# Causal mask of the row-maximum scores: from TensorE's mask matmuls to a fused mask and maximum on VectorE

## What was changed

The score matmuls stay, the mask matmuls behind them go. On DVE the one maximum per bank becomes one instruction per head: it adds the mask (bf16, from SBUF) to the scores in PSUM, multiplies by -1, writes the product as bf16 to a scratch tile `masked`, and leaves the minimum, which is the negated masked maximum, in `nmax`. A semaphore increment (`settle`) stands ahead of each bank's instructions in looped steps. `ones`, used only while the constants are prepared, now lies in a slot of `prob`.

```diff
-        ones = sb("ones", [P, T])
+        ones = prob[:, T_BANKS - 1, :]
...
+        masked = sb("masked", [P, 3, T], BF16)
...
                 dve.wait_ge(s_full, S_BANKS * b + n + 1)
-                dve.tensor_reduce(nmax[:, qt, h:h + nh], S[n % 3][:, 0:nh * w].rearrange("p (h w) -> p h w", h=nh),
-                                  AX.X, ALU.max, negate=True).then_inc(s_max, 1)
+                settle(dve, b)
+                for i in range(nh):
+                    last = dve.tensor_tensor_reduce(
+                        masked[:, n % 3, w * i:w * i + w], S[n % 3][:, w * i:w * i + w],
+                        cstb[:, CB_S + 4 * P - w:CB_S + 4 * P], -1.0, 3e38, ALU.add, ALU.min,
+                        nmax[:, qt, h + i:h + i + 1])
+                last.then_inc(s_max, 1)
...
                     h = h0 + i
-                    pe.matmul(S[n % 3][:, w * i:w * i + w], QQ[par][:, h // 2, P * qt:P * qt + P],
-                              KS[h % 2][:, 0:w], start=True, stop=True)
-                    last = pe.matmul(S[n % 3][:, w * i + P * qt:w * i + w], identb,
-                                     cstb[:, CB_S + 3 * P:CB_S + 4 * P], start=False, stop=True,
-                                     skip_group_check=True)
+                    last = pe.matmul(S[n % 3][:, w * i:w * i + w], QQ[par][:, h // 2, P * qt:P * qt + P],
+                                     KS[h % 2][:, 0:w], start=True, stop=True)
                 last.then_inc(s_full, 1)
```

## What the kernel has to compute

```python
att = jnp.einsum('bhqd,bkd->bhqk', q, k) / jnp.sqrt(jnp.float32(D))
causal = jnp.tril(jnp.ones((T, T), dtype=bool))
att = jnp.where(causal[None, None], att, jnp.float32(-jnp.inf))
att = jax.nn.softmax(att, axis=-1)
out = jnp.einsum('bhqk,bkd->bhqd', att, v)
```

## The kernel as it stood

| what | value |
|---|---|
| time, median of 3 runs (lowest to highest) | 1259.72 us (1257.32 to 1261.06) |
| span of the profiled execution, which is its own time | 1257.5 us |
| PE busy | 1056.7 us (84%) |
| PEld busy | 817.8 us (65%) |
| DVE busy | 809.5 us (64%) |
| ACT busy | 470.5 us (37%) |
| POOL busy | 439.7 us (35%) |
| the chain that ended last, by engine | PE 61%, DVE 15%, issue 13%, POOL 6% |
| maxima over `S` (L865) | 352 instructions, 208.3 us on DVE |
| mask matmuls (L1318) | 512 instructions, 118.2 us on PE, overlapping with others |

### Profiler output for the unedited kernel

The page is one execution under the profiler, slowest core; times in us unless marked ns, Lnnn a source line. Parts: engine busy times, 40 slices in busy tenths (PEclk is TensorE's granted clock), DMA queues, the critical chain, the costliest instruction groups (busy, mean ns, idle before and its releaser), DMA issues.

```text
span 1257.5 us, 24922 instructions
## 1 busy us (share of the span) xinstructions
PE 1056.7 (84%) x6849; PEld 817.8 (65%) x6903; DVE 809.5 (64%) x1734; ACT 470.5 (37%) x884; POOL 439.7 (35%) x420
## 2 busy tenths in 40 slices
PE   3779798797897978979883389898989898999995
PEld 1446565564655645556552279797979797988995
DVE  5967666675666766678325266767666666666663
ACT  1024434343343443434450134343434343443442
POOL 4120202204123041220222454646564646446442
PEclk9779989898898998989996599898989898999998
DMA  6230120211202112021001232323232323321221
GB/s 222 51 132 23 28 60 3 51 34 24 66 4 51 35 25 63 4 51 35 20 18 34 86 92 40 97 34 96 39 92 42 92 38 69 64 41 30 36 35 15
DMA packets 51417, 65.03 MB, mean 52 GB/s; under 512 B 10593, under 2 KB 40099, under 8 KB 51093
## 3 DMA queue, kind: packets, MB, share of 16 engines
q1 hardware_dynamic: 35364, 46.30, 12.2%
q0 software_dynamic: 15984, 17.86, 8.8%
HBM read 33.91 MB, written 18.02 MB: 41 GB/s over the span
## 4 chain that ended last, share of the span: by engine, by line
PE 61%; DVE 15%; issue 13%; POOL 6%; DMA 2%; ACT 2%; SPq 1%; DVEq 1%; ACTq 0%; POOLq 0%
PE S L1515 15%; PE PV L1537 9%; PE S L1537 8%; PE T L1256 5%; PE S L1316 4%; PE PV L1367 4%; DVE nmax L865 4%; PE T L1333 4%; POOL expert_lists L517 3%; PE M L1391 3%; PE M L1256 3%; POOL qraw L498 2%; PE T L1346 2%; DVE qraw L809 2%; DVE hTs L1231 2%
## 5 line engine op out<-in xcount | busy, mean ns | idle before, releaser
L657 ACT ACTIVATE prob<-T 128x512 f32<-128x512 f32 x320 | 188.9, 597 | 289.6 <-PE T L1333 288.6
L865 DVE TENSOR_REDUCE nmax<-S 128x1 f32<-128x384 f32 (+3 forms) x352 | 208.3, 636 | 82.2 <-PE S L1318 80.9
L1515 PE MATMUL S<-W,xgT 128*128 x852 | 217.2, 404 | 2.0 <-DVE xgT L1190 1.8
L1316 PE MATMUL S<-KS,Q 128*128 128x384 f32 (+3 forms) x512 | 166.3, 387 | 56.0 <-DVE nmax L865 33.9
L749 ACT ACTIVATE hTs<-hT 128x512 fp32r<-128x512 f32 x142 | 88.7, 624 | 299.6 <-DVE hT L1218 299.6
L1333 PE MATMUL T<-Q,K 128*128 128x384 f32 (+3 forms) x512 | 189.8, 440 | 9.2 <-DMA Q<-mT 9.2
L1218 DVE TENSOR_TENSOR hT<-T,biasT 128x512 f32<-128x512 f32 x142 | 91.5, 686 | 137.9 <-PE T L1256 137.9
L1515 PEld LDWEIGHTS S<-W,xgT 128*128 128x128 f32 x852 | 156.4, 190 | 36.2 <-issue 4.9
L587 POOL DMA_INDIRECT out<-yrow,slot_now x71 | 119.7, 1686 | 153.9 <-DVE yrow L1208 140.8
L1316 PEld LDWEIGHTS S<-KS,Q 128*128 128x128 f32 x512 | 104.6, 207 | 67.9 <-DVE nmax L865 41.4
L1537 PE MATMUL PV<-W,hTs 128*128 x864 | 123.5, 304 | 28.0 <-DVE hTs L1231 28.0
(11 more groups left out here) (157 smaller groups left out, 1455.6 us busy)
## 6 DMA issues: line engine op xcount, KB each, us to landing
raw<-in_L_ffn_W SPq DMA_DIRECT2D x16, 1024.0 KB, 5.3
Q<-qhi SPq DMA_DIRECT2D x128, 64.0 KB, 2.0
xres<-in_L_attn_x SPq DMA_DIRECT2D x8, 512.0 KB, 4.6
Q<-qlo SPq DMA_DIRECT2D x64, 64.0 KB, 2.0
out<-xres SPq DMA_DIRECT2D x8, 512.0 KB, 2.9
xn_rows<-xh SPq DMA_DIRECT2D x8, 512.0 KB, 2.9
xg<-xn_rows,tok_now POOLq DMA_INDIRECT x71, 2.8
out<-yrow,slot_now POOLq DMA_INDIRECT x71
```

Of the source, the lines that this page charges most:

```text
L657: act.activation(prob[:, k, :], TT[k % 2][:, :], ACT.Exp).then_inc(exps, 1)
L865: dve.tensor_reduce(nmax[:, qt, h:h + nh], S[n % 3][:, 0:nh * w].rearrange("p (h w) -> p h w", h=nh), AX.X, ALU.max, negate=True).then_inc ...
L1316: pe.matmul(S[n % 3][:, w * i:w * i + w], QQ[par][:, h // 2, P * qt:P * qt + P], KS[h % 2][:, 0:w], start=True, stop=True)
L1515: last = pe.matmul(S[c][:, :], xgT[par][rows][:, P * k:P * k + P], Wf[:, bass.ds(2 * WE * half + WE * part + F * k + 512 * c, 512)], start ...
```

## Forecast, written ahead of the run

The prediction took VectorE to become the bound of the score-bank stretch once its added work exceeded its idle time. Some 2 us in each of seven overlapped batches and about 5 us in the first made about 18 us: 1278 us, range 1242 to 1315.

## On the chip

The kernel now needs 0.7% more time.

The changed kernel takes 1268.45 us (median of 4 runs, 1267.13 to 1271.65) against 1260.39 us before (4 runs, 1257.32 to 1262.54). The ratio is 1.007, 95% interval 1.0051 to 1.0089: slower by 0.7%, some 8 us.

The account below looks back on a forecast made before the run.

Parts of the forecast that it names:

- some 2 us more in each of seven overlapped batches: Attention: time expected to be added per overlapped batch, with VectorE becoming the bound of the score-bank stretch.
- 5 us in the first: First batch, whose scores have no softmax beside them: about 5 us more time expected.
- about 8 us of VectorE work per batch: Attention maxima: VectorE's expected added work per batch, from longer maxima plus delivery of each instruction's own maximum.
- 2.9 us for the columns and 64 starts: Attention maxima per batch: 64 fused instructions take 30.9 us where 44 maxima took 28.0 us.
- half of 10.6 us for delivering 64 maxima: Fused instructions each deliver their own maximum: at 166 ns, 64 cost 10.6 us per batch; half was taken.
- the fused form runs at the rate of the plain maximum: Attention maxima: assumed rate of the fused instructions, 684 ns for 512 elements and 550 ns for 384.
- VectorE's idle time would absorb the work first: Score-bank stretch of 37.5 us: about 8 us of added work set against VectorE's 7.0 us idle.
- TensorE's saving: Attention scores: removing 64 mask matmuls per batch, at 0.04 to 0.09 us each, saves TensorE 2.6 to 5.8 us.
- that case, faster, near 1235 us: Free delivery, 2.9 us fits VectorE's idle time, TensorE returns about 4 us in each of seven batches; faster: chance 0.33.

## Looking back

### Why the direction was right and the size too large

The forecast was slower, because VectorE would gain more work than it could hide in its idle time: some 2 us more in each of seven overlapped batches and 5 us in the first, 18 us in all (by its own terms 19), so 1278 us in a range of 1242 to 1315 us. The kernel became slower, by 8 us in place of 18. In the profiled execution the seven batches (the stretch from the first batch's last maximum to the last batch's) took 5.1 us longer, 0.7 us each, and the first batch 2.0 us.

**The main cause is VectorE's added work, and it was forecast.** With the fused instructions in and the mask matmuls left in place the kernel took 1277.6 us against 1260.7 us. There VectorE's busy time over the seven overlapped batches rose by 18.3 us (372.64 to 390.90 us), its idle time stayed almost as it was (161.4 against 162.7 us), and the batches took 17.0 us longer. TensorE's relief does not make up for it: with only the mask matmuls taken out the kernel took 1246.7 us, 13.9 us less, and beside the fused instructions their removal was worth 9.3 us (1277.6 to 1268.3 us).

**What VectorE's work consists of.** Over the seven batches, 9.1 us is the number of instructions: plain maxima, one per head, 64 per batch in place of 44, with all else as before, brought VectorE from 372.64 to 381.75 us. Another 3.5 us is the semaphore increment ahead of each bank. The remaining 5.7 us of the 18.3 us is left for the fused operation itself, by difference; single executions scatter by up to 2 us, so this part is the least certain. In the first batch, which has no increments, 44 plain maxima kept VectorE busy for 24.7 us, 64 plain ones took 26.1 us, and 64 fused ones kept it busy for 26.7 us.

The kernel's time does not divide in the same way. The per-head plain maxima alone made it 3.6 us slower (0.6 to 7 us) and the increments alone 3.4 us (2 to 8 us), which leaves some 10 of the 16.9 us (give or take 5) for the fused operation or for the three acting together. Which of these it is stays open.

**The step that was mis-sized: about 8 us of VectorE work per batch.** It was made of 2.9 us for the columns and 64 starts, and of half of 10.6 us for delivering 64 maxima at the price of a small instruction. Measured, it was 2.2 us per overlapped batch (15.5 us over seven in the changed kernel, 17.3 us in a second execution of it) and 2.0 us in the first. That the fused form runs at the rate of the plain maximum was right (687 against 684 ns for 512 elements). The 2.9 us were added up from durations; the number of instructions by itself measured 1.2 to 1.3 us per batch. The 5.3 us for delivery is not there: the accumulator read is an instruction of its own, 83 ns long, but the next fused instruction starts together with it, and fused instructions of 128 columns start 0.21 us apart although each lasts 0.29 us. Durations do not add where neighbours overlap.

**A second step was wrong in the other direction: that VectorE's idle time would absorb the work first.** The forecast set the 8 us against the 7.0 us in which VectorE was idle in one stretch of 37.5 us. That stretch holds 34 of a batch's 44 maxima; over a whole batch VectorE is idle for 23 us on average. Little of it was a reserve. With the fused instructions and all mask matmuls VectorE got 18.3 us more work over seven batches, its idle time went from 162.7 to 161.4 us, and the stretch grew by 17.0 us. With the increments alone, 3.5 us of work made the stretch 3.8 us longer. With plain maxima per head, 9.1 us of work made it 6.7 us longer in the profiled execution, which was the longest of ten; the kernel's median time grew by only 3.6 us, so there a good part may have been absorbed. The two engines wait for each other in turns: in the kernel before VectorE waits 80.9 us for score banks, and TensorE's matmul and load queues wait 30.7 and 36.2 us for maxima, so work of either is on the path at some time.

**That the direction came out right is in part luck.** The two errors work against each other. With VectorE's work at its measured 2.2 us per batch, the forecast's own reckoning would have hidden all of it in the 7.0 us of idle time and left TensorE's saving to show; it named that case, faster, near 1235 us. The kernel is slower because most of a small cost was exposed and TensorE's saving did not cover it, not because a large cost overran the idle time.

**TensorE's saving** was put at 2.6 to 5.8 us per batch in work. With only the mask matmuls taken out, PE's busy time over the seven batches fell by 24.8 us (462.85 to 438.10 us), 3.5 us per batch, and beside the fused instructions by 24.6 us (470.33 to 445.75 us): this lies within the range. From the kernel before to the changed one it fell by only 17.1 us, since with the fused instructions in, the same matmuls kept PE busy for 7.5 us more. In time the saving came to 13.9 us over the whole kernel beside the old maxima. The granted clock fell as well. In the kernel before it is 1.00 from 253.6 to 267.3 us; in the changed kernel, at the same place of the batch, 0.88 (from and to, length, busy PE, PEld, DVE, ACT, POOL, then granted clock, DMA share and GB/s):

```profile
253.60:267.30 13.70, 12.97 (x103) 8.89 (x105) 10.40 (x21) 6.13 (x11) 1.04 (x1) 1.00 0.22 73
```

```profile
254.00:268.00 14.00, 12.44 (x80) 8.16 (x81) 10.96 (x53) 5.78 (x12) 1.04 (x1) 0.88 0.23 77
```

In the changed kernel TensorE spends part of this stretch at its lower level, 1.2 GHz (the granted clock is 0.50 from 258 to 260 us). Before that, from 252 to 256 us, it was busy for 2.08 of 4.00 us and waited 1.92 us for a maximum. Over the seven batches the mean is 0.91 in place of 0.93. That takes something from the saving, but it does not make the kernel slower: without the mask matmuls and with the old maxima the clock falls to the same 0.91 and the kernel is 13.9 us faster; with the mask matmuls and the fused maxima the clock stays at 0.93 and the kernel is 16.9 us slower. What the saving would be at an unchanged clock was not tried.

### What to carry to other kernels

Before moving work from TensorE to VectorE inside a loop where each waits for the other, look at how many instructions VectorE gets: here one maximum per bank served up to four heads, and splitting it per head gave VectorE 9.1 us more work over seven batches and made the kernel 3.6 us slower (0.6 to 7 us) before any mask was added. Keeping the number is not enough for a gain: with the mask fused only where a bank holds one head, 44 instructions as before, the kernel took 1260.0 us, as before (ratio 0.9997, 0.9972 to 1.0023). Idle time that one engine shows in such a ping-pong is no reserve to book in full; compare its idle time across variants, and if it stays while busy time grows, the added work is on the path. Price a sequence of instructions by the distance between their starts, not by the sum of their durations.

### What had not been expected of the hardware

The fused mask-and-maximum, which reads PSUM and SBUF and writes bf16, lasts 687 ns for 512 columns and 286 ns for 128, and its separate accumulator read of 83 ns overlaps the next instruction.

Taking small matmuls out of TensorE's stream lowered its granted clock, 0.93 to 0.91 over 540 us, beside the old maxima as beside the fused ones; with the mask matmuls left in and the fused maxima it stayed at 0.93. In the first batch it is 0.89 before and 0.50 throughout in the changed kernel, and so it is without any mask matmuls beside the old maxima. In the changed kernel this cost nothing there, since VectorE was busy for 26.72 of 26.9 us; in the kernel that kept half of the mask matmuls PE was busy for 26.78 us at the same 0.50, and the first batch took 28.7 us in place of 24.9 us. The Trainium skill, "TensorE: Matmul & The Clock Gate", Part 1, says that the array's clock is held at half by default and that activity releases it. The rows agree on the two levels, 0.50 and 1.00; but in the changed kernel's first batch PE was busy for 24.71 of 26.90 us and the clock stayed at 0.50 all the same.

176 semaphore increments placed ahead of VectorE's instructions cost 3.5 us of its time, about 20 ns each. They are not counted as busy themselves; the maxima behind them lasted as long as before, and neighbours overlapped less.
